# Weights, keys and queries of a graph layer in one block, with the keys' gathers in a ring of two tiles

### Which function is being tuned?

```python
xn = _layernorm(x, axis=-1)
# relational messages: 20 weights of 256x256, a row gathered for each edge, summed by destination
h_all = jnp.einsum('ni,rio->nro', xn, weight)
agg = jax.nn.relu(jax.ops.segment_sum(h_all[src, rel] * norm, dst, num_segments=6250))
# attention of the second order: 8 heads of 32
q, k, v = (xn @ Wqkv.T + bqkv) split into heads
v1 = jnp.concatenate([ones, v], axis=-1)
qn = _normalize(q * scale) * (scale * temperature)
kn = _normalize(k) * scale
vN = v1 / N
kv_mod = jnp.einsum('bhni,bhnj,bhne->bhije', kn, kn, vN)     # the moments
kv = jnp.einsum('bhnd,bhne->bhde', kn, vN)
vsum = jnp.sum(vN, axis=-2)
y = A * einsum('bhni,bhnj,bhije->bhne', qn, qn, kv_mod) + scale ** 2 * einsum(qn, kv) + scale ** 4 * vsum
x1 = x + agg + (y[..., 1:] / y[..., :1]) @ Wproj.T + bproj
# then a layer of 8 experts of which each node takes one
return x1 + ffn(_layernorm(x1))
```

### What does the change do?

Weights, moments and readout share one block; `w_ready` (16 marks) stands where the first border was and `mom_ready` (7 marks) where the second was. The keys' rows get a ring of two tiles, whose slots the first tile of queries then takes. The zeroing and copying of weights is split between VectorE and ScalarE. At the end of `moments` the last tile's multiplications come ahead of its sums, both engines empty the accumulators, the moments are scaled in 7 operations where there were 35. The last tile of `relations` is stored in five parts, and GpSimd isn't drained at the ends of blocks.

```diff
     def block(self):
-        return self.ctx.enter_context(self.nc.Block())
+        return self.ctx.enter_context(self.nc.Block(no_gpsimd_drain=True))
...
 # relations, sync
+                if is_last(n):
+                    for m in range(half):
+                        part = slice(m * 1024, (m + 1) * 1024)
+                        sp.wait_ge(emptied[0], half * (n - 1) + (m + 1))
+                        sp.wait_ge(emptied[1], half * (n - 1) + (m + 1))
+                        sp.dma_start(out[(n - 1) * P:n * P, part], rows[:, k, part]).then_inc(stored[k], 16)
+                    return
...
 # Gather
+    def pool_group(self, pool, i, j):
+        slot = (i - 1) % self.depth * self.per + j
+        for t in range(GE):
+            col = ((i - 1) * self.per + self.first + j) * GE + t
+            self.nc.gpsimd.indirect_dma_start(
+                self.rows[:, slot, t, :], None, self.table,
+                bass.IndirectOffsetOnAxis(ap=self.keep.idxT[:, col:col + 1], axis=0)).then_inc(self.gathered[slot], 16)
...
     def pool_fetch_tile(self, pool, i):
         for j in range(self.per):
-            after(pool, self.summed, self.per * (i - 2) + (j + 1))
-            for t in range(GE):
-                ...
+            after(pool, self.summed, self.per * (i - 1 - self.depth) + (j + 1))
+            self.pool_group(pool, i, j)
...
 # moments, gpsimd (in weights before: g.pool_fetch_tile(pool, 1))
-            nc.gpsimd.memset(v1[:], 1.0).then_inc(zeroed, 1)
-            nc.gpsimd.memset(kr[:], 1.0).then_inc(zeroed, 1)
-            for a in (pairsT, restT, oneT, keep.mom, keep.momw):
+            for i in range(1, g.depth + 1):
+                g.pool_fetch_tile(pool, i)
+            pool.wait_ge(w_ready, W_READY)
+            for a in (restT, oneT, keep.mom, keep.momw):
                 nc.gpsimd.memset(a[:], 0.0).then_inc(zeroed, 1)
-            for i in range(2, TILES + 1):
+            for i in range(g.depth + 1, TILES + 1):
                 g.pool_fetch_tile(pool, i)
+            q = Ahead(nc, keep, g.table, ring, fetched)
+            for j in (3, 4):
+                pool.wait_ge(g.summed, GPT_KEYS * (TILES - 2) + (j - 3) + 1)
+                q.pool_group(pool, j)
+            for j in range(3):
+                pool.wait_ge(g.summed, GPT_KEYS * (TILES - 1) + j + 1)
+                q.pool_group(pool, j)
...
 # moments, vector, after the last tile
+            v.wait_ge(zeroed, 6)
             v.wait_ge(multiplied, HP * TILES)
-            for h2 in range(2):
-                ...
+            empty(nc.vector.tensor_copy, 0)      # ScalarE: empty(nc.scalar.copy, 1)
+            g.vector_add(v, TILES, 0)
+            g.vector_add(v, TILES, 1)
             v.wait_ge(turned, 1)
             for h2 in range(2):
-                for hp in range(HP):
-                    for t in range(TPH):
-                        nc.vector.tensor_scalar(keep.mom[:, (2 * hp + h2) * TPH + t, dst], ...)
+                nc.vector.tensor_scalar(mom[:, :, h2, 0, dst], pairs_in[:, :, 0, src], ...).then_inc(mom_ready, 1)
+                nc.vector.tensor_scalar(mom[:, :, h2, 1:TPH, dst], pairs_in[:, :, 1:TPH, src], ...).then_inc(mom_ready, 1)
...
 # moments, tensor
-            pe.wait_ge(zeroed, 7)
+            pe.wait_ge(w_ready, W_READY)
             project(1)
+            pe.wait_ge(zeroed, 6)
...
+            last_k, last_turn = (TILES - 1) % 2, (TILES - 1) // 2 + 1
+            for hp in range(HP):
+                multiply(TILES, hp)
+            g.tensor_sum(pe, TILES, 0, last_k, last_turn)
+            g.tensor_sum(pe, TILES, 1, last_k, last_turn)
             pe.wait_ge(emptied, 6)
             for hp in range(HP):
                 (transposes of pairsT and restT)
             last.then_inc(turned, 1)
+            g.tensor_sum(pe, TILES, 2, last_k, last_turn)
...
 # readout: sync, scalar, vector and tensor begin with
+            wait_ge(mom_ready, MOM_READY)
 # readout, gpsimd
-            for i in range(1, TILES + 1):
+            for i in range(2, TILES + 1):
                 g.pool_fetch_tile(pool, i)
...
 # weights: ScalarE zeroes 3/8 of aggT and copies wT, wpT, which VectorE did
```

More of the change, by code:

```diff
@@ L327, in _ @@
             pairs(sp, body, TILES)
-            sp.wait_ge(stored[0], (TILES // 2 + 1) * 16)
+            sp.wait_ge(stored[0], (TILES // 2 + half) * 16)
             sp.wait_ge(stored[1], (TILES // 2) * 16)
@@ L447, with __init__ @@
 class Gather:
-    def __init__(self, nc, s, keep, table, first, per, tag, counted=0, own_banks=True):
+    def __init__(self, nc, s, keep, table, first, per, tag, counted=0, own_banks=True, ring=None, gathered=None, depth=1):
         self.nc, self.keep, self.table, self.first, self.per = nc, keep, table, first, per
@@ L456, in __init__ @@
         k = f"g_{tag}"
-        self.rows = s.sb(f"{k}_rows", [P, per, GE, C])
+        self.depth = depth
+        self.rows = s.sb(f"{k}_rows", [P, per, GE, C]) if ring is None else ring
         self.hot = s.sb(f"{k}_hot", [P, per, GE, WIN])
@@ L526, in vector_hot, with tensor_sum @@
         v.load(self.node_regs, self.keep.base[0:1, bass.ds((at - 1) * self.per + self.first, self.per)])
[L528 removed]
+    def tensor_sum(self, pe, i, j, k=0, turn=None):
+        slot = k * self.per + j
         pe.wait_ge(self.hot_ready, i)
[L530 removed]
+        pe.wait_ge(self.gathered[slot], ((i if turn is None else turn) - self.counted) * (16 * GE))
         after(pe, self.added, self.per * (i - 1) + (j - 1 if j or self.per % 2 == 0 else 0))
@@ L535, in tensor_sum @@
                 last = self.nc.tensor.matmul(self.sums[j][:, k * WIN:(k + 1) * WIN],
-                                             self.rows[:, j, t, k * P:(k + 1) * P], self.hot[:, j, t, :],
+                                             self.rows[:, slot, t, k * P:(k + 1) * P], self.hot[:, j, t, :],
                                              start=(t == 0 and k == 0), stop=(t == GE - 1), skip_group_check=True)
@@ L561, in vector_fill, with __init__, pool_group @@
         v.wait_ge(g.norms_ready, 1)
+class Ahead:
+    def __init__(self, nc, keep, table, ring, gathered):
+        self.nc, self.keep, self.table, self.rows, self.gathered = nc, keep, table, ring, gathered
+    def pool_group(self, pool, j):
+        for t in range(GE):
+            col = (GPT_KEYS * TILES + j) * GE + t
+            self.nc.gpsimd.indirect_dma_start(
+                self.rows[:, j, t, :], None, self.table,
+                bass.IndirectOffsetOnAxis(ap=self.keep.idxT[:, col:col + 1], axis=0)).then_inc(self.gathered[j], 16)
 def heads(a, n):
@@ L595, in root_inverse, with moments @@
     step(nc.vector.reciprocal(inv[:], inv[:]))
-def moments(nc, keep, g):
+W_READY = 16
+MOM_READY = 7
+def moments(nc, keep, g, ring, fetched, block, w_ready, mom_ready):
     with Scope(nc) as s:
@@ L622, in moments, with empty @@
         zeroed, steps, kd_ready, emptied, turned = (s.sem(n) for n in ("zeroed", "dve_steps", "kd_ready", "emptied", "turned"))
-        block = s.block()
+        def empty(copy, h2):
+            rows = slice(64 * h2, 64 * h2 + DV)
+            rest = acc[rows, HP, 0:HP * (RES + 1)].rearrange("p (a f) -> p a f", f=RES + 1)
+            copy(pairsT[rows], acc[rows, 0:HP, :]).then_inc(emptied, 1)
+            copy(restT[rows, :, h2 * RES:(h2 + 1) * RES], rest[:, :, 0:RES]).then_inc(emptied, 1)
+            copy(oneT[rows, :], rest[:, :, RES]).then_inc(emptied, 1)
         @block.gpsimd
         def _(pool):
-            nc.gpsimd.memset(v1[:], 1.0).then_inc(zeroed, 1)
-            nc.gpsimd.memset(kr[:], 1.0).then_inc(zeroed, 1)
-            for a in (pairsT, restT, oneT, keep.mom, keep.momw):
+            for i in range(1, g.depth + 1):
+                g.pool_fetch_tile(pool, i)
+            pool.wait_ge(w_ready, W_READY)
+            for a in (restT, oneT, keep.mom, keep.momw):
                 nc.gpsimd.memset(a[:], 0.0).then_inc(zeroed, 1)
-            for i in range(2, TILES + 1):
+            for i in range(g.depth + 1, TILES + 1):
                 g.pool_fetch_tile(pool, i)
+            q = Ahead(nc, keep, g.table, ring, fetched)
[5 more added lines that the diff above has]
+                q.pool_group(pool, j)
         @block.scalar
@@ L644, in tile @@
                                    heads(kv[:, C + 2 * hp * D:C + (2 * hp + 2) * D], D)).then_inc(v_ready, 1)
-            act.wait_ge(zeroed, 7)
+            act.wait_ge(w_ready, W_READY)
+            nc.scalar.copy(v1[:, :, 0:1], keep.ones[:, 0:HEADS].rearrange("p (h o) -> p h o", o=1)).then_inc(zeroed, 1)
+            nc.scalar.copy(kr[:, :, RES:RES + 1], keep.ones[:, 0:HEADS].rearrange("p (h o) -> p h o", o=1)).then_inc(zeroed, 1)
             loop(act, tile)
+            act.wait_ge(zeroed, 6)
+            act.wait_ge(multiplied, HP * TILES)
+            empty(nc.scalar.copy, 1)
         @block.vector
@@ L685, in _, with body @@
                 part(hp)
-            def body(i):
+            def body(i, k, turn):
                 if not is_last(i):
```

(97 more changed lines are left out.)

33 lines of the change are left out of this document (17 added, 16 removed).

### What did one profiled run look like?

One profiled execution on the slowest core, in us unless ns is written; L12 is line 12 of the kernel. 1 busy time (PEld: TensorE's weight loads), 2 busy tenths in 40 slices (PEclk: granted clock), 3 DMA queues, 4 the chain that ended last, 5 costly groups with the idle time before them and its releaser, 6 DMA issues. The chain is left out here.

```text
span 3559.7 us, 61553 instructions
## 1 busy us (share of the span) xinstructions
PE 3162.2 (89%) x20567; PEld 2658.1 (75%) x20567; DVE 1911.3 (54%) x4301; ACT 866.9 (24%) x1722; POOL 1706.4 (48%) x1871
## 2 busy tenths in 40 slices
PE   4999999958888888879999999999999589839987
PEld 3888888845555555569999999999999577728876
DVE  5444444447777777745655555555555344334333
ACT  2222222211011000102222222222222146434443
POOL 0000000027777777747777777777777301223322
PEclk8999999979999999959999999999999789869999
DMA  3454444433333333323443434334343432021221
GB/s 131 190 212 187 204 197 194 207 127 105 105 103 104 105 105 103 105 68 105 116 116 114 116 114 116 114 116 117 114 116 113 129 110 87 29 71 55 65 57 30
DMA packets 146724, 415.83 MB, mean 117 GB/s; under 512 B 41794, under 2 KB 75066, under 8 KB 140242
## 3 DMA queue, kind: packets, MB, share of 16 engines
q0 software_dynamic: 86432, 233.63, 23.0%
q1 hardware_dynamic: 60210, 181.17, 13.1%
HBM read 260.04 MB, written 155.57 MB: 117 GB/s over the span
## 5 line engine op out<-in xcount | busy, mean ns | idle before, releaser
L499 POOL DMA_INDIRECT g_queries_rows<-table,k_idxT x980 | 931.1, 950 | 337.9 <-issue 289.4
L499 POOL DMA_INDIRECT g_keys_rows<-table,k_idxT x588 | 561.0, 954 | 252.8 <-issue 174.5
L437 PE MATMUL r_acc<-r_w_high,r_xT 128*128 128x512 f32 x1960 | 538.0, 393 | 11.4 <-DVE r_xT L390 11.4
L535 PE MATMUL g_queries_sum<-g_queries_hot,g_queries_rows 128*128 128x64 f32 x3920 | 486.8, 279 | 22.6 <-DMA g_queries_rows<-table,k_idxT 17.7
L535 PEld LDWEIGHTS g_queries_sum<-g_queries_hot,g_queries_rows 128*128 128x128 f32 x3920 | 471.2, 197 | 28.8 <-issue 14.3
L852 ACT COPY q_fT<-q_turned 128x512 f32<-128x512 f32 x441 | 255.2, 587 | 830.8 <-PE q_turned L962 830.8
L437 PEld LDWEIGHTS r_acc<-r_w_high,r_xT 128*128 128x128 f32 x1960 | 365.6, 189 | 86.0 <-issue 11.7
L974 PE MATMUL q_y<-k_mom,q_fT 128*128 128x66 f32 x3136 | 423.7, 280 | 0.0
L974 PEld LDWEIGHTS q_y<-k_mom,q_fT 128*128 128x128 f32 x3136 | 397.7, 199 | 17.3 <-issue 17.3
L535 PEld LDWEIGHTS m_turn<-g_keys_hot,g_keys_rows 128*128 128x128 f32 x2352 | 285.4, 198 | 121.0 <-DVE k_aggT L544 57.4
L535 PE MATMUL m_turn<-g_keys_hot,g_keys_rows 128*128 128x64 f32 x2352 | 305.0, 285 | 69.5 <-DMA g_keys_rows<-table,k_idxT 60.7
(11 more groups left out here) (271 smaller groups left out, 4356.8 us busy)
## 6 DMA issues: line engine op xcount, KB each, us to landing
table<-k_aggT SPq DMA_DIRECT2D x49, 2560.0 KB, 7.5
g_queries_rows<-table,k_idxT POOLq DMA_INDIRECT x980
rows<-n_both SPq DMA_DIRECT2D x7, 1792.0 KB, 6.6
g_keys_rows<-table,k_idxT POOLq DMA_INDIRECT x588
k_stage<-in_L_ffn_Wd_dram SPq DMA_DIRECT2D x8, 1024.0 KB, 8.0
x<-q_res SPq DMA_DIRECT2D x49, 128.0 KB
n_both<-x SPq DMA_DIRECT2D x7, 896.0 KB, 5.1
r_x<-in_x_dram POOLq DMA_DIRECT2D x48, 128.0 KB, 2.3
```

Source lines behind the costliest of these rows:

```text
L437: last = nc.tensor.matmul(acc[:, c % BANKS, :], xT[:, k, a, kc, :], w[:, kc, c * RPC:(c + 1) * RPC, :].rearrange("p r o -> p (r o)"), star ...
L499: self.nc.gpsimd.indirect_dma_start(self.rows[:, j, t, :], None, self.table, bass.IndirectOffsetOnAxis(ap=self.keep.idxT[:, col:col + 1], ...
L535: last = self.nc.tensor.matmul(self.sums[j][:, k * WIN:(k + 1) * WIN], self.rows[:, j, t, k * P:(k + 1) * P], self.hot[:, j, t, :], start= ...
```

### How long did it take before?

| What | before |
|---|---|
| time, median of 3 (lowest to highest) | 3556.91 us (3554.15 to 3562.58) |
| the profiled execution: its time / its span | 3561.36 us / 3559.7 us |
| mean granted clock of TensorE | 0.929 |
| moments, 1050 to 1300 us: PE / VectorE / POOL busy, gathers, clock | 214.35 / 189.86 / 189.44 us, 199, 0.95 |
| end of moments, 1500 to 1550 us: PE / POOL busy, clock | 34.15 / 16.46 us, 0.69 |
| start of readout, 1550 to 1600 us: PE / POOL busy, clock | 42.58 / 34.60 us, 0.50 |
| readout, 2000 to 2400 us: PE / VectorE / POOL busy, gathers, clock | 391.93 / 222.04 / 302.85 us, 320, 0.95 |
| store of one tile of `table`, issue to landing | 7.5 us |

### Faster or slower?

Faster: a run takes 1.5% less time than it did.

| What | before | after |
|---|---|---|
| time, median (lowest to highest) | 3558.93 us (3554.15 to 3562.58) | 3503.92 us (3501.68 to 3507.29) |
| ratio to before, 95% interval | | 0.9847 (0.983 to 0.9864) |
| the profiled execution's span | 3559.7 us | 3505.7 us |
| mean granted clock | 0.929 | 0.935 |

The kernel got 55 us faster, 54.0 us between the two profiled spans. Marks that both traces have show where. All are starts, but for the gather's end and the span.

The account below looks back on a forecast made before the run. Moments was taken as bound by POOL's gathers, readout as near the limits of TensorE and POOL. Terms 17 + 4 + 15 + 4 + 2 = 42 us took 3556.9 to 3515 us, likeliest range 3498 to 3533 us.

Parts of the forecast that it names:

- Moments is bound by POOL's gathers, not by TensorE: Keys' stage: POOL issues gathers one after another, 576 at 1.258 us each, and waits for a sum only 12 times.
- 17 us for 12 gathers fewer and the earlier sum: Keys' stage: 24 gathers fetched early leave 564, and POOL goes on at about 795 us; 17 us saved.
- 3 to 4 us of small waits saved: Keys' stage: POOL's 12 short waits for a sum, 3.7 us in all, go away; 4 us in the sum.
- 15 us for the tail: Last gather of keys to readout, 28.43 us: sums beside the emptying, two engines emptying and 7 scalings save 15 us.
- Borders and drains 2 us: Block borders and drains: 2 us saved in all.
- 4 us of the last store of relations in parts: The last store, done in parts, saves perhaps 4 of its 7.5 us.
- Readout moves as a whole, and early gathers add little: Readout: TensorE's low clock (0.50) in the first tile hides the gathers, so fetching early adds little; the stage only shifts.
- 15 us either way by the clock at the start of readout: First 46 us of readout: half a clock there is worth over 15 us, faster or slower.

### Why was the prediction right in direction and 12 to 13 us short?

I forecast 42 us (3515 us, between 3498 and 3533 us); 55 us came by the medians, 54.0 between the two profiled spans. The main cause of the measured outcome is that the end of the keys' stage no longer works one step after another at half the clock. Between the two traces this tail, from the last gather of keys to the first projection of queries, went from 28.4 to 5.5 us and its clock from 0.56 to 1.00; that is 22.9 of the 54.0 us. With only the last tile's order of work put back it took 21.6 us and the kernel was 12 us slower by ratio, with the whole old tail (order, emptying by one engine, 35 scalings) it took 28.2 us and the kernel was 16 us slower. Behind it stand GpSimd's shorter chain of gathers with 15.0 us, the drain with 12.4 us, and the earlier start of the attention stages with 5.5 us.

- **Moments is bound by POOL's gathers, not by TensorE: right.** TensorE was 86% busy and POOL (GpSimd) 76%, and yet POOL set the pace: each gather is followed by 0.30 us that counts as idle, 1.25 us from start to start. The Trainium skill (Perfetto Trace Analysis, "GPSIMD Engine Instruction") says to take spacings of starts and not durations on this engine; by that, the trace agrees, 12 gathers fill 15.0 of a tile's 15.1 us. With the ring cut to one tile POOL restarted 8.2 us earlier, had 12 gathers more to do and ended 7.6 us later. With GpSimd's zeroing put ahead of the second tile's gathers it lost 7.4 us of its 8 us of idle time, and its last gather came 7.4 us earlier; the whole kernel took 3496.22 us (ratio 0.982, 0.9804 to 0.9837).
- **17 us for 12 gathers fewer and the earlier sum: right.** 12 gathers are 15.1 us, and POOL restarted 2.3 us earlier on top of the 5.5 us by which the stage began earlier. I had also said that TensorE's first multiplication would wait for the zeroing; it did, to 781.04 us, while its data were ready at about 771 us, as the kernel with the early zeroing shows. That the last gather ended at 1500.91 us, where I had 1501, is luck: the forecast counts 3 to 4 us of small waits that there weren't, and leaves out the 5.5 us by which the stage began earlier.
- **3 to 4 us of small waits saved (4 in the sum): wrong.** The 12 waits for a sum in the kernel before were 0.3 us at longest. That is the gap that follows every gather, so there was nothing to save. The pace went from 1.258 to 1.262 us and took 2.4 us back.
- **15 us for the tail: mis-sized, measured 22.9.** I gave one figure for three changes, without a price for each. Emptying by two engines and 7 scalings for 35 measured 6.6 us, and the new order of the last tile, sums beside the emptying and behind the multiplications, 16.1 us. The part I left out is the clock: with the old order TensorE waits 1.94 us for VectorE, and the stretch that follows ran at 0.52; with the new one it had 1.00 from 1495 us to the projection. By an estimate from the spacing of its rows, about 8 of the 16 us are this. That the order brings the clock with it is not shown by a run that varies the clock alone: all four traces with the old order had 0.55 or 0.56 over the tail, two of the four with the new one 1.00 and two 0.75, and those two tails took 8.0 us.
- **Borders and drains 2 us: wrong, the drain alone is 12.4.** I had given the 2 us without a row. The step that failed was to look only where the diff moves work. The flag that leaves out GpSimd's drain acts on every block, the last of the program too. The span ended 11.7 us after the last scatter began, and 2.6 us without the drain; the border between gating and experts lost 3.3 us. The kernel before with nothing but this flag went from 3558.39 to 3544.38 us (ratio 0.9955, 0.9938 to 0.9972). The kernel after with the drain put back was 8 us slower by ratio, which alone is not clear of noise; its trace has 9.2 us more at the end and 3.6 us at the border. Around the attention stages leaving out the drain moved the marks by 0.3 to 1.3 us.
- **4 us of the last store of relations in parts: right.** The first load of the attention weights came 5.5 us earlier, 0.7 us of which lies ahead of the change (the last multiplications of relations). That leaves 4.8 us for the 4 of the forecast. This term was read from the two traces, and not run by itself.
- **Readout moves as a whole, and early gathers add little: right.** It took 1258.9 us against 1257.4. Its first tile ran almost wholly at 0.50 in both, and TensorE waited for no gather there in either.
- **15 us either way by the clock at the start of readout: it was there, in another run.** I had the low clock over the first 46 us; it lasted 57 us of readout in the kernel before and 55 in the kernel after, and so played no part in the 55 us. In one execution of the kernel with the whole old tail the clock rose 15 us after readout's start, and that execution was 13 us faster than its three fellows.

So 42 us become the 54 of the traces by 10.4 us more for the drain, 7.9 for the tail, 0.4 for the gathers and the earlier sum, 0.8 for the store and 0.7 ahead of it, less 6.4 for the small waits and 1.8 in readout and experts. Not settled is why the clock stayed low over the first 54 to 58 us of readout in seven traces and over 15 us in one; none of the runs varied that alone.

### What carries over to other kernels?

An engine that only issues can bound a stage while it counts as busy for three quarters of the time: count its instructions times the spacing of their starts, and ask of each idle stretch of it whether queued work could be brought forward into it, and whether something that others wait for stands behind that work. A wait of the same length as the gap that follows every instruction is no wait. A flag that acts on every block is priced at every block, first of all at the last one, where nothing hides it.

### What did the runs show of the hardware?

- **The drain.** At the end of the program the drain of GpSimd cost 9.1 to 9.2 us in both pairs of kernels, between gating and experts 3.6 to 3.9 us, and around the attention stages 0.3 to 1.3 us (one pair).
- **The clock under load.** In the kernel after TensorE was busy all the time from 1517 to 1561 us and was granted 0.50 (1.2 GHz) throughout:

```profile
1517.00:1561.00 44.00, 43.99 (x197) 42.28 (x198) 16.39 (x31) 5.80 (x11) 25.79 (x28) 0.50 0.30 85
1561.00:1571.00 10.00, 10.00 (x84) 9.27 (x83) 6.11 (x16) 3.03 (x7) 3.79 (x4) 0.97 0.15 43
```

  The engine had been idle for 5.32 us before 1512.88 us, and the clock fell in that idle time. The Trainium skill (TensorE: Matmul & The Clock Gate, "What's actually happening") has the throttled state as the default and activity as what releases it. This trace agrees that the low stretch follows an idle one, but through 44 us in which TensorE was busy the clock was not released; the measurement decides here. In the profiled execution of the kernel with the whole old tail put back it rose 15 us after the same stage began.
